# Edge pass: every second pair's sums joined with the running sums by an identity product, and copied back by ScalarE

## The edit

Of the two pairs of a quarter, the even one is collected into `ps_sum[0]` and added by DVE, as before. The odd one is collected into `ps_sum[1]` with its accumulation group left open; one quarter later PE adds the tile's running sums to it by a product with the identity (`join`), and ACT copies the bank over the running sums (`store`). New semaphores `joined` and `stored` order the add, the join, the copy and the next add; `added` counts half as often. The even add moves to just behind `weigh`. PE and ACT now read the tile numbers too, three register loads a batch each.

```diff
@@ ScalarE
+            def store(m, q, tile):
+                act.wait_ge(joined, m * 4 + (q + 1))
+                nc.scalar.copy(k.acc[:, bass.ds(tile, 1), :].rearrange("p a c -> p (a c)"), ps_sum[1][:, 0:ROW]).then_inc(stored, 1)
...
             def batch(n, j, new, met, old, ahead):
+                older = not (isinstance(n, int) and n < 3)
                 for q in range(4):
+                    if q == 0 and older:
+                        before = node_tiles(act, k, n - 3, 1)
+                    if old and q % 2 == 1:
+                        tiles = node_tiles(act, k, n - 2, q // 2)
                     for pair in range(2):
...
+                    if q == 0 and older:
+                        store(n - 3, 3, before[3])
+                    if q > 0 and old:
+                        store(n - 2, q - 1, tiles[(2 * q - 1) % 4])
                     if old and q < 3:
                         hot_rows(n - 2, q + 1)
@@ TensorE
-                pe.wait_ge(added, m * PB + (p + 1))
+                if p % 2 == 0:
+                    pe.wait_ge(added, m * 4 + (q + 1))
+                else:
+                    pe.wait_ge(stored, m * 4 + q)
                 for v in range(2):
                     b = 2 * (p % 4) + v
-                    last = nc.tensor.matmul(ps_sum[p % 2][:, 0:ROW], onehot_f[:, b, :], weighted[:, b, :], start=v == 0, stop=v == 1)
+                    last = nc.tensor.matmul(ps_sum[p % 2][:, 0:ROW], onehot_f[:, b, :], weighted[:, b, :], start=v == 0,
+                                            stop=v == 1 and p % 2 == 0)
                 last.then_inc(summed, 1)
+
+            def join(m, q, tile):
+                pe.wait_ge(added, m * 4 + (q + 2))
+                nc.tensor.matmul(ps_sum[1][:, 0:ROW], k.ident[:, :], k.acc[:, bass.ds(tile, 1), :].rearrange("p a c -> p (a c)"),
+                                 start=False, stop=True).then_inc(joined, 1)
...
+                    if q == 0 and older:
+                        join(n - 3, 3, before[3])
+                    if q > 0 and old:
+                        join(n - 2, q - 1, tiles[(2 * q - 1) % 4])
                     if old:
                         collect(n - 2, 2 * q)
                         collect(n - 2, 2 * q + 1)
@@ VectorE
             def accumulate(m, p, tile):
                 dve.wait_ge(summed, m * PB + (p + 5))
-                dve.wait_ge(added, m * PB + (p + 2))
+                dve.wait_ge(added, m * 4 + (p // 2 + 1))
+                dve.wait_ge(stored, m * 4 + p // 2)
...
-                nc.vector.tensor_tensor(k.acc[:, at, :], k.acc[:, at, :], ps_sum[p % 2][:, 0:ROW], ALU.add).then_inc(added, 1)
+                nc.vector.tensor_tensor(k.acc[:, at, :], k.acc[:, at, :], ps_sum[0][:, 0:ROW], ALU.add).then_inc(added, 1)
 
             def fade_first(m, tile):
                 dve.wait_ge(fade_met, m + 2)
-                dve.wait_ge(added, m * PB + 2)
+                dve.wait_ge(added, m * 4 + 1)
+                dve.wait_ge(stored, m * 4)
...
                         weigh(n - 2, q, s2)
+                    if q == 0 and older:
+                        accumulate(n - 3, 6, before[2])
+                    if q > 0 and old:
+                        accumulate(n - 2, 2 * (q - 1), (first if q == 2 else tiles)[(2 * (q - 1)) % 4])
                     if new and q == 1:
                         one_hot(n, 1)
                     for b in range(2):
                         if new:
                             multiply(n, 2 * q + b)
-                        if q == 0 and older:
-                            accumulate(n - 3, 6 + b, before[2 + b])
-                        if q > 0 and old:
-                            accumulate(n - 2, 2 * (q - 1) + b, (first if q == 2 else tiles)[(2 * (q - 1) + b) % 4])
```

More of the change, by code:

```diff
@@ L692, in edge_pass @@
             sem("weighted_ready"), sem("away_ready"), sem("onehot_f_ready"), sem("summed"), sem("added"))
+        joined, stored = sem("joined"), sem("stored")
         block = ctx.enter_context(nc.Block())
@@ L839, in _ @@
             batch(NBATCH + 1, (NBATCH + 1) % 3, False, False, True, False)
+            last = node_tiles(act, k, NBATCH - 1, 1)
+            store(NBATCH - 1, 3, last[3])
         @block.tensor
@@ L903, in batch @@
             def batch(n, j, new, met, old):
+                older = not (isinstance(n, int) and n < 3)
                 for q in range(4):
+                    if q == 0 and older:
+                        before = node_tiles(pe, k, n - 3, 1)
+                    if old and q % 2 == 1:
+                        tiles = node_tiles(pe, k, n - 2, q // 2)
                     for p in (2 * q, 2 * q + 1):
@@ L930, in _ @@
             batch(NBATCH + 1, (NBATCH + 1) % 3, False, False, True)
+            last = node_tiles(pe, k, NBATCH - 1, 1)
+            join(NBATCH - 1, 3, last[3])
         @block.vector
@@ L1050, in batch @@
                         one_hot(n + 1, 0)
-            nc.vector.memset(k.arena[:, 0:NT * ROW], 0.0).then_inc(added, 2)
+            nc.vector.memset(k.arena[:, 0:NT * ROW], 0.0).then_inc(added, 1)
             for s in range(3):
@@ L1068, in _ @@
             last = node_tiles(dve, k, NBATCH - 1, 1)
-            for b in range(2):
-                accumulate(NBATCH - 1, 6 + b, last[2 + b])
+            accumulate(NBATCH - 1, 6, last[2])
 def linear_attention(nc, k):
```

## What the kernel has to compute

```python
h = (x @ W.T).reshape(n, H, D)                      # H = 8 heads of D = 32
alpha = einsum(h[src], a_src) + einsum(h[dst], a_dst)
alpha = alpha + sum(relu(edge_attr @ edge_W.T + edge_b) * h[dst], -1)
alpha = where(alpha >= 0, alpha, 0.2 * alpha)
ex = exp(alpha - segment_max(alpha, dst)[dst])
attn = ex / segment_sum(ex, dst)[dst]
out = segment_sum(h[src] * attn[..., None], dst)    # dst is sorted
```

## The kernel as it stood

| | before |
|---|---|
| time, median of three runs | 2666.03 us |
| profiled execution: its own time, its span | 2663.1 us, 2661.4 us |
| mean granted TensorE clock | 0.945 |
| busy, whole span: PE, DVE, ACT, POOL | 2110.0, 1844.6, 1209.4, 1257.7 us |
| collecting products on PE (L875) | 1760 passes, 465.5 us busy |
| accumulations on DVE (L970) | 440, 185.9 us busy |
| PE idle before L875, put down to the accumulation | 168.9 us |

### Profiler output for the unedited kernel

The page is one execution under the profiler, slowest core; times in us unless marked ns, Lnnn a source line. Parts: engine busy times, 40 slices in busy tenths (PEclk is TensorE's granted clock), DMA queues, the critical chain, the costliest instruction groups (busy, mean ns, idle before and its releaser), DMA issues. The chain is left out here.

```text
span 2661.4 us, 55294 instructions
## 1 busy us (share of the span) xinstructions
PE 2110.0 (79%) x12705; PEld 1687.7 (63%) x12706; DVE 1844.6 (69%) x4035; ACT 1209.4 (45%) x3132; POOL 1257.7 (47%) x1410
## 2 busy tenths in 40 slices
PE   0297757787777778777878785877999999999994
PEld 0165435555555555555555553767989888989983
DVE  3588969999899989998999998473333333333331
ACT  0065615555555555555555553543333333333331
POOL 3022027777667767776776750042334333333431
PEclk9998889999899999999999997578999999999997
DMA  6334058777677767776777764354222222222224
GB/s 161 98 140 138 3 171 249 218 215 212 189 216 211 213 191 212 218 212 193 213 217 208 215 177 124 119 163 134 34 36 36 34 34 36 34 34 36 36 34 112
DMA packets 235949, 367.77 MB, mean 138 GB/s; under 512 B 48143, under 2 KB 183835, under 8 KB 235481
## 3 DMA queue, kind: packets, MB, share of 16 engines
q0 software_dynamic: 63296, 159.73, 24.7%
q1 hardware_dynamic: 166077, 199.18, 24.4%
q10 hardware_dynamic: 6348, 6.40, 0.7%
HBM read 316.04 MB, written 61.97 MB: 142 GB/s over the span
## 5 line engine op out<-in xcount | busy, mean ns | idle before, releaser
L746 POOL DMA_INDIRECT rows<-h_rows,row_idx x880 | 844.3, 959 | 356.8 <-issue 245.6
L875 PE MATMUL ps_sum<-weighted,onehot_f 128*128 128x264 f32 x1760 | 465.5, 410 | 199.0 <-DVE arena L970 168.9
L771 ACT ACTIVATE enc<-ps_enc 128x512 f32<-128x512 f32 x440 | 262.6, 597 | 527.0 <-PE ps_enc L850 517.4
L875 PEld LDWEIGHTS ps_sum<-weighted,onehot_f 128*128 128x128 f32 x1760 | 310.7, 195 | 297.5 <-ACT onehot_f L790 159.8
L863 PE MATMUL ps_hd<-hd,onehot 128*128 128x264 bf16 x2640 | 376.9, 280 | 34.8 <-issue 17.2
L1874 PE MATMUL e_ps_ht<-e_rows_t,w_now 128*128 128x128 f32 x3360 | 400.0, 278 | 0.0
L1874 PEld LDWEIGHTS e_ps_ht<-e_rows_t,w_now 128*128 128x128 f32 x3360 | 385.1, 193 | 5.9 <-issue 0.2
L1836 POOL DMA_INDIRECT node_out<-e_out,node_row x105 | 181.6, 1730 | 421.8 <-ACT e_out L1918 332.3
L1884 PE MATMUL e_ps_y<-arena,hidden_t 128*128 x1680 | 380.0, 380 | 0.0
L1884 PEld LDWEIGHTS e_ps_y<-arena,hidden_t 128*128 128x128 f32 x1680 | 311.5, 190 | 38.9
L947 DVE TENSOR_TENSOR prod<-enc,ps_hd 128x528 f32<-128x528 f32 x440 | 306.5, 698 | 21.5 <-PE ps_hd L863 11.3
(11 more groups left out here) (358 smaller groups left out, 2693.5 us busy)
## 6 DMA issues: line engine op xcount, KB each, us to landing
hd<-hd_part_rows SPq DMA_DIRECT2D x440, 198.0 KB
loc_row<-local_rows SPq DMA_DIRECT2D x110, 256.0 KB
w_raw<-in_W SPq DMA_DIRECT2D x16, 1024.0 KB, 12.2
rows<-h_rows,row_idx POOLq DMA_INDIRECT x880
hd_part_rows<-h_parts SPq DMA_DIRECT2D x49, 198.0 KB, 2.0
h_rows<-h_row SPq DMA_DIRECT2D x49, 136.0 KB, 1.7
base_rows<-base_ring SPq DMA_DIRECT2D x49, 128.0 KB, 1.7
g_base<-base_rows SPq DMA_DIRECT2D x7, 896.0 KB
```

Source lines behind the costliest of these rows:

```text
L746: pool.indirect_dma_start(rows[s][:, v, :], None, k.h_rows[:, :], bass.IndirectOffsetOnAxis(ap=src_idx[s][:, v:v + 1], axis=0)).then_inc(r ...
L771: nc.scalar.activation(enc[:, p % 2].rearrange("p v (h d) -> p v h d", d=HW)[:, :, :, 0:D], ps_enc[:, :, :].rearrange("p v (h d) -> p v h ...
L875: last = nc.tensor.matmul(ps_sum[p % 2][:, 0:ROW], onehot_f[:, b, :], weighted[:, b, :], start=v == 0, stop=v == 1)
```

## Forecast, written ahead of the run

DVE was taken to bound the edge pass, about 55 batches of 21.56 us. 75 us saved less 25 us of fade waits gives 50, less a little for PE turns 46: 2620 us predicted, range 2598 to 2654.

## Measured

Run time went down by 1.5%.

The changed kernel takes 2626.22 us (median of four runs, 2623.34 to 2628.69) against 2666.16 us for the kernel before in the same runs: 39.9 us less, a ratio of 0.9853 with a 95% interval of 0.9832 to 0.9874. The forecast was 2620 us.

What follows compares the result with a forecast made beforehand.

Steps and rivals of the forecast that it cites:

- DVE without 220 additions: Edge pass, DVE: four fewer accumulations a batch save 1.37 us of 21.56, over 55 batches 75 us.
- additions one product earlier: Normal quarter, DVE: adds straight after the weighing, one product (0.61 us) earlier, time the join fills; no saving of its own.
- wait of the fade for add, join and copy: Head of a batch: the first tile's fade waits on DVE some 0.4 to 0.5 us more, 25 us in all.
- joins delaying the next weighing: Edge pass, PE: no such delay named; only a little for tighter PE turns, taking the 50 us gain to 46.
- the rest: copies, register loads: ACT has room for 220 copies of some 0.4 us; tile numbers read on PE and ACT hide behind queued work.
- DVE sets the pace: Edge pass: DVE is the busiest engine, 189.30 us of a steady 200, against PE 156.42 and ACT 112.05.
- In a normal quarter the join hides: Joins add 2.1 us a batch to PE's 16.9, making 19.0, under DVE's 20.2; each fills time before the collecting.
- PE could become the pace, 2700 us: Rival, edge pass: PE's waits and 0.5 us round trips a quarter make batches 22.2 us; chance of slower 0.11.

## Looking back

### Why the prediction was right, and which steps of it missed

The change made the kernel 39.9 us faster, and the main cause is that DVE, the pace of the edge pass, has 220 additions fewer: worth 76.1 us, measured between two kernels with the same order of work, with and without them (2641.69 and 2565.63 us). About 56 us of that went into two waits of DVE behind the identity products (the joins): one before the fade, the scaling of the first tile's running sums once a batch, and one before the batch's first weighing of the gathered rows. 25 us came back from the order of the additions.

| step | forecast | measured |
|---|---|---|
| DVE without 220 additions | -75 | -76.1 (2641.69 to 2565.63 us) |
| additions one product earlier | not in the sum | -25.0 (2666.73 to 2641.69 us) |
| wait of the fade for add, join and copy | +25 | about +37 (30.4 by moving the fade away, which itself brings a gap of some 7; 36.8 listed in the trace) |
| joins delaying the next weighing | "hides", at most +4 | +19.1 (2595.80 to 2576.66 us) |
| the rest: copies, register loads | 0 | +4, within the spread of the runs |
| total | -46 | -40.5 (2666.73 to 2626.22 us); -39.9 in the runs side by side |

- *DVE sets the pace, and an addition is worth the 0.34 us between two starts, not its 422 ns.* Right in the main: 76.1 us over 220 are 0.346 us each. That it fits so closely is in part chance, for the figure also holds some 5.5 us of waits at clock drops that went with the additions, and outside the edge pass the two profiled executions differ by another 6. With the odd sums left out DVE ran a batch in 19.94 us without a listed wait.
- *The fade at the head of a batch must wait for add, join and copy, 0.4 to 0.5 us.* The mechanism was right, the size too small: DVE's listed wait before the fade is 0.54 to 0.75 us in most batches and 36.8 us in all. The forecast's 25 us were a third too low. It named the steps of the chain but didn't add them up: the addition ended at 1011.23 us of the profile, the join began at 1011.66, behind both fetches and the fade's own product, and took 0.71 us, the copy began at 1012.62 and took 0.38, and the fade began at 1013.35; 0.25 and 0.35 us of that are hand-overs between engines. Moving the fade behind the reduction of the logits, where nothing needs it yet, took 30.4 us off.
- *In a normal quarter the join hides; PE works 19.0 us of a batch, under DVE's 20.2.* This step failed for the last quarter. The sum of PE's work did fit, but the work has an order: behind that quarter's join and collecting PE turns the exponentials back, and the next batch's weighing needs them. The join pushed the turning by about 0.3 us past the moment when DVE was free. Leaving out the identity products, with everything else kept, closed that gap and took 19.1 us off (DVE's waits there went from 16.2 us in 49 batches to 2.4 in one).
- *The even addition stands earlier, so the join has time.* True, but the forecast saw no value in the order itself. With all additions kept on DVE and only moved ahead of a product, the kernel took 2641.69 us, 25.0 us less. By the traces some 18 us of it are two gaps on DVE at the head of a batch, 0.12 us before a product that waits for PE's fetch, and 0.20 us before the fade, which waits for an addition of DVE's own. With only the two additions moved that stand there, the steady batch was as short, but the kernel gained only 12.1 us (2652.79). Its trace has eight drops of PE's granted clock against six before, some 3 us of the difference, and its runs spread from 2646.43 to 2658.49 us, so how the 25 us divide is known only roughly. The rest is read from the traces alone: PE, released 0.6 us sooner, is further on when its clock drops, and DVE then waits 0.80 to 0.86 us for it instead of 1.42 to 1.47.
- *PE could become the pace, 2700 us.* Did not happen. With the fade's wait removed the kernel fell to 2595.80 us, so DVE still led outside the one quarter above, with PE busy 179.84 of 200 us in a steady stretch.

The misses of 25 us on one side and about 31 us on the other nearly cancelled. That a forecast of 2620 us came so near to 2626.22 is luck to that extent.

On the clock: in the kernel before, PE idled 1.73 us for the additions at 532 us of the profile, PE's clock dropped, and the granted clock was 0.74 from 535 to 540 us, a mean of its two levels, 1.2 and 2.4 GHz; eight passes took 3.40 us instead of 2.02. In the changed kernel the join leaves 0.85 us of that idle time, the granted clock stayed at 1.00 from 500 to 700 us, and at the same place of a batch, at 532 us, the eight passes took 2.29 us. It isn't the join alone that does this. With the identity products left out and the fade late, PE idled 1.39 us at this place, and the granted clock was 1.00 from 965 to 1185 us as well; there the odd additions, which PE had waited for, were gone all the same. In the table, these drops are part of the order's 25.0 us and of the additions' 76.1. The Trainium skill, in "TensorE: Matmul & The Clock Gate", section "Part 1: The HAM clock gate", says that TensorE's clock has two levels, the half for an idle engine and the full for a busy one. The trace agrees: its clock records have 0.5 and 1.0 of full speed and nothing between, and the lower level follows the idle time.

On DVE's own results: the trace shows 0.33 us between the starts of two instructions of 0.28 us of which the second waits, by a semaphore, for the result of the first, and 0.20 us from such an instruction to an independent one behind it. The Trainium skill, in "VectorE: DVE Perf Modes", section "The DRAIN you can't avoid", says that a following instruction of the same engine isn't safe in reading what the one before wrote unless a semaphore or another instruction lies between. The kernel has the semaphores, so no run here shows the unsafe case, only what the waits cost.

### What to carry to other kernels

Take an instruction off the engine that sets the pace at its start-to-start step, and then follow each result of the work that you hand to another engine to whoever waits for it first: that the other engine's sum of work fits into the batch says nothing of the one quarter in which something urgent is queued behind it. When a change moves an instruction as well as removing one, time the move alone; gaps of 0.12 and 0.20 us between starts weren't listed as idle time here, and 55 batches made 7 and 11 us of them. When a chain crosses engines, count its hand-overs too, 0.25 and 0.35 us here. Where a wait is for a result that is needed late, move the waiting instruction before shortening the chain.

### What the runs showed that was not expected

- Reordering alone, no work removed, was worth 25.0 us (a ratio of 0.9902, 0.988 to 0.9923), on an engine that the windows showed 95% busy.
- The 220 copies by ACT, 379 ns each of 128 x 264 f32 from PSUM, and three register loads a batch each on PE and ACT left only 4 us together, no more than the spread of the runs, once the fade stood late and the joins were left out. Ahead of the fade the copy does count.
- The drops of PE's granted clock in the steady batches, which before made DVE wait six times for 1.42 to 1.47 us, are gone in the changed kernel.
- The same move of the fade brought 30.4 us in the changed kernel and nothing in the one before (a ratio of 1.001, 1.0 to 1.002). In the one it removed a wait for another engine of 0.68 us a batch; in the other a gap of 0.20 us behind a result of DVE's own, and one of 0.13 us opened at the next instruction of that kind.
